# Four-layer transformer mix, fp32: tail-only zeroing of the expert rows, and a batch-by-batch order in layers 1 and 2

**Profiler page.** One profiled execution on the slowest core, in us unless ns is written; L12 is line 12 of the kernel. 1 busy time (PEld: TensorE's weight loads), 2 busy tenths in 40 slices (PEclk: granted clock), 3 DMA queues, 4 the chain that ended last, 5 costly groups with the idle time before them and its releaser, 6 DMA issues.

```text
span 1709.7 us, 18390 instructions
## 1 busy us (share of the span) xinstructions
PE 1348.7 (79%) x6484; PEld 1133.6 (66%) x6484; DVE 1066.1 (62%) x1879; ACT 551.8 (32%) x872; POOL 722.4 (42%) x342
## 2 busy tenths in 40 slices
PE   5479799999798388835979888987899888976628
PEld 4379678699686387734757676766677667755416
DVE  6149765659764254426866433388658965996984
ACT  2120221310311266621425344433552344332001
POOL 3122011542002555555623334376647564753562
PEclk9759887889696699976989999999999999996858
DMA  7990000220000488852301222212121212200001
GB/s 288 412 412 32 13 25 22 92 85 25 1 0 31 153 240 249 250 163 69 105 25 64 69 103 74 82 67 74 56 80 68 81 63 85 68 13 25 25 19 42
DMA packets 57787, 164.64 MB, mean 96 GB/s; under 512 B 6480, under 2 KB 26208, under 8 KB 57568
## 3 DMA queue, kind: packets, MB, share of 16 engines
q1 hardware_dynamic: 42992, 112.48, 20.4%
q10 hardware_dynamic: 10096, 38.40, 5.7%
q0 software_dynamic: 4608, 12.59, 2.2%
HBM read 109.97 MB, written 53.48 MB: 96 GB/s over the span
## 4 chain that ended last, share of the span: by engine, by line
PE 19%; DVE 16%; POOL 8%; issue 7%; ACT 4%; DMA 0%; DVEq 0%; POOLq 0%; ACTq 0%
PE bank L348 6%; PE bank L352 6%; PE bank L351 6%; POOL w_lo L537 4%; DVE G L370 3%; ACT w_hi L1240 2%; DVE bank L1827 2%; POOL VW L370 2%; DVE acc L1851 2%; DVE F L1851 1%; DVE hid_lo L1781 1%; PE bank L932 1%; DVE acc L1983 1%; DVE G L1765 0%; POOL acc L497 0%
## 5 line engine op out<-in xcount | busy, mean ns | idle before, releaser
L537 POOL TENSOR_TENSOR w_lo<-raw,w_hi 128x1536 fp32r<-128x1536 f32 x48 | 168.7, 3515 | 284.6 <-ACT w_hi L1240 262.5
L348 PE MATMUL bank<-x_hi,w_hi 128*128 128x512 f32 (+1 forms) x560 | 224.6, 401 | 63.1 <-POOL w_lo L537 38.6
L351 PE MATMUL bank<-x_lo,w_hi 128*128 128x512 f32 (+1 forms) x560 | 216.2, 386 | 0.0
L352 PE MATMUL bank<-x_hi,w_lo 128*128 128x512 f32 (+1 forms) x560 | 215.5, 385 | 0.0
L482 POOL TENSOR_TENSOR w_lo<-raw,w_hi 128x1024 fp32r<-128x1024 f32 (+2 forms) x57 | 140.7, 2469 | 121.4 <-ACT w_hi L1086 119.6
L348 PEld LDWEIGHTS bank<-x_hi,w_hi 128*128 128x128 f32 x560 | 112.5, 201 | 95.4 <-POOL w_lo L537 49.2
L348 PE MATMUL bank<-hid_hi,w_hi 128*128 128x512 f32 x328 | 131.9, 402 | 31.3 <-DVE hid_lo L1457 19.6
L479 POOL CAST w_hi<-raw 128x1024 fp32r<-128x1024 f32 (+2 forms) x21 | 23.3, 1110 | 268.0 <-issue 200.2
L351 PE MATMUL bank<-hid_lo,w_hi 128*128 128x512 f32 x328 | 129.9, 396 | 0.0
L352 PE MATMUL bank<-hid_hi,w_lo 128*128 128x512 f32 x328 | 129.5, 395 | 0.0
L352 PEld LDWEIGHTS bank<-x_hi,w_lo 128*128 128x128 f32 x560 | 111.9, 200 | 20.4
(11 more groups left out here) (396 smaller groups left out, 3612.2 us busy)
## 6 DMA issues: line engine op xcount, KB each, us to landing
raw<-in_skill SPq DMA_DIRECT2D x32, 768.0 KB, 4.2
xs<-we_hi ACTq DMA_DIRECT2D x7, 3072.0 KB, 31.5
raw<-in_l1e SPq DMA_DIRECT2D x38, 513.0 KB, 4.5
xs<-we_hi ACTq DMA_DIRECT2D x5, 2560.0 KB, 28.6
raw<-in_shared SPq DMA_DIRECT2D x16, 768.0 KB, 4.2
base<-xs SPq DMA_DIRECT2D x38, 256.0 KB, 3.5
ys<-F SPq DMA_DIRECT2D x38, 256.0 KB, 4.8
K<-in_l3e SPq DMA_DIRECT2D x16, 512.0 KB, 3.5
```

The source lines that it names most:

```text
L348: i = nc.tensor.matmul(out, sh, mh, start=first, stop=False)
L351: nc.tensor.matmul(out, sh, ml, start=False, stop=False)
L352: return nc.tensor.matmul(out, sl, mh, start=False, stop=last)
L537: nc.gpsimd.tensor_tensor(w_lo[n % W3_SLOTS][:], raw[n % 2][:], w_hi[n % W3_SLOTS][:].bitcast(F32), ALU.subtract).then_inc(w_ready.sem, 1)
```

**Old kernel.**

| | us |
|---|---|
| median of 3 runs | 1705.32 |
| lowest, highest | 1702.97, 1709.03 |
| the profiled execution, its own time | 1711.46 |
| its span in the profile | 1709.7 |

**Task.**

```python
x = x + _L0_ffn_ref(_L0_cond_ref(x, ...))      # x is (4, 512, 256) fp32: 4 batches of 512 tokens
x = x + _L1_ffn_ref(_L1_cond_ref(x, ...))
x = x + _L2_ffn_ref(_L2_cond_ref(x, ...))
x = x + _L3_ffn_ref(_L3_cond_ref(x, ...))

def _L1_ffn_ref(x, router_W, router_b, sW1, sb1, sW2, sb2, eW1, eb1, eW2, eb2):   # E = 15, K = 3
    shared = relu(xt @ sW1 + sb1) @ sW2 + sb2
    probs = softmax(xt @ router_W + router_b)
    top_p, top_i = top_k(probs, 3)
    cw = zeros((n, 15)).at[arange(n)[:, None], top_i].set(top_p)
    h = relu(einsum('nd,edh->neh', xt, eW1) + eb1)
    ye = einsum('neh,ehd->ned', h, eW2) + eb2
    return shared + einsum('ned,ne->nd', ye, cw)

def _L2_cond_ref(x, w, W_base, b_base, As, Bs):
    return x @ W_base.T + b_base + 2 * einsum('bter,eor,be->bto', einsum('btc,erc->bter', x, As), Bs, w)
```

**Modification.** Each expert's region grows by 256 slots. The twelve zero stores of the whole array are dropped. After the last pair's placement VectorE writes the end of each expert's rows to `tails`, and SyncE (8 experts) and ScalarE (7) each store 256 zero rows behind it. SyncE waits for these stores before it reads the first tile. The shared expert's down products move behind the placement of both batches, and the tile table moves ahead of the adding of layer 1's result to `xT`. In the router of layer 1 and in the first steps of layer 2 each batch goes through its steps before the other, on TensorE, ScalarE and VectorE.

```diff
-REGION1 = BATCH * T
-ROWS1 = ROUTED * REGION1 + (ROUTED - 1) * SLOTS1
+REGION1 = BATCH * T + SLOTS1
+ROWS1 = ROUTED * REGION1
...
+        zeros = we_hi[:, 0:2 * D]
+        tails = sb("tails", [P, ROUTED], U32)
...
+        def zero_tail(engine, e):
+            end = engine.value_load(tails[0:1, e:e + 1], min_val=0, max_val=ROWS1 - SLOTS1)
+            engine.dma_start(slots1(A["xs"], end), zeros.bitcast(F32).rearrange("p (s d) -> p s d", s=2)
+                             ).then_inc(zeroed.sem, 16)
...
 # SyncE, ahead of the tiles
+            sp.wait_ge(*tails_ready(0, 1))
+            for e in range(ZERO_SP):
+                zero_tail(sp, e)
             sp.wait_ge(*tab_ready(0, 1))
+            sp.wait_ge(*zeroed(0, ROUTED))
             sp.wait_ge(*scattered(PAIRS - 1, 2 * NT * TOP1))
...
 # ScalarE, behind the second pair's last router step
+            act.wait_ge(*tails_ready(0, 1))
+            for e in range(ZERO_SP, ROUTED):
+                zero_tail(act, e)
...
 # ScalarE, in the first pair's layer 0
-            def zero_slots(n):
-                lo, hi = (ROWS1 // ZERO_ROWS * (n + i) // ZERO_PIECES for i in range(2))
-                dst = A["xs"].rearrange("(r p a) d -> p r (a d)", p=P, a=4)[:, lo:hi]
-                act.dma_start(dst, we_hi[:].bitcast(F32).unsqueeze(1).broadcast_to([P, hi - lo, CWE])
-                              ).then_inc(zeroed.sem, 16)
...
-                            if it == 0:
-                                zero_slots(4 * cc + 2 * u + ml)
...
-                        if it == 0:
-                            zero_slots(8 + 2 * u + m)
...
 # TensorE, layer 1 (before: all of each step for both u)
+                cond1(0)
+                cond1_rows(0)
+                cond1(1)
+                logits1(0)
+                cond1_rows(1)
+                logits1(1)
+                wh, wl = weights(g0 + C_SHARED)
+                shared_up(0)
+                rank(0)
+                shared_up(1)
+                rank(1)
+                for u in U:
+                    pe.wait_ge(*sh_lo(it, 2 * u + 2))
+                    ...   # shared down products; before, these stood ahead of both ranks
...
 # VectorE, layer 1
+                for u in U:
+                    ...   # h_lo of u, then its rows (hrow)
+                    if u == 1:
+                        choose(0)
+                    logits_in(u)
+                choose(1)
+                place_rows(0)
+                place_rows(1)
+                for u in U:
+                    for m in range(KD):
+                        dve.wait_ge(*sh_hi(it, 2 * u + m + 1))
+                        v.tensor_tensor(hid_lo[u][:, m, :], B(u, m)[:], hid_hi[u][:, m, :].bitcast(F32),
+                                        ALU.subtract).then_inc(sh_lo.sem, 1)
+                tmp = [acc[u][:].rearrange("p t d -> p (t d)") for u in U]
+                if it == PAIRS - 1:
+                    tile_table()
...
+                def tile_table():
+                    v.tensor_copy(tails[:], cnt[:, 1:E1]).then_inc(tails_ready.sem, 1)
+                    ...   # the table as before, with `since` set to 0 for tiles past the last expert
...
 # VectorE, layer 2 (TensorE and ScalarE likewise)
                 for u in U:
                     if it == 0:
                         combine(u)
-                for u in U:
                     for m in range(KD):
                         dve.wait_ge(*accT_ready(it, 2 * u + m + 1))
                         step(v.tensor_tensor(xT[2 * it + u][:, m, :], xT[2 * it + u][:, m, :], B(u, 2 + m)[:], ALU.add))
                     split_x(2, u)
-
-                for u in U:
                     dve.wait_ge(*hA_hi(it, u + 1))
...
-                for u in U:
                     for m in range(KD):
                         dve.wait_ge(*l2c_hi(it, 2 * u + m + 1))
```

More of the change, by code:

```diff
@@ L61 @@
 Y_LAG = 5
-ZERO_ROWS, ZERO_PIECES = 4 * P, 12
+ZERO_SP = 8
 def l2_chunk(it, c):
@@ L225, in build @@
         idx_tiles = sig("idx_tiles", 0)
+        tails_ready = sig("tails_ready", 0)
         zeros_made, zeroed = (sig("zeros_made", 0), sig("zeroed", 0, 16))
@@ L404, in store_y @@
                              ).then_inc(y_out[j % 4].sem, 16)
+            sp.wait_ge(zeros_made.sem, 1)
+            sp.wait_ge(*tails_ready(0, 1))
+            for e in range(ZERO_SP):
+                zero_tail(sp, e)
             sp.wait_ge(*tab_ready(0, 1))
+            sp.wait_ge(*zeroed(0, ROUTED))
             sp.wait_ge(*scattered(PAIRS - 1, 2 * NT * TOP1))
@@ L486, in scatter @@
                 u, t, j = n // (NT * TOP1), n // TOP1 % NT, n % TOP1
-                if it == 0 and n == 0:
-                    pool.wait_ge(*zeroed(0, ZERO_PIECES))
                 if n % (NT * TOP1) == 0:
@@ L707, in _, with cond1 @@
                         mm.then_inc(oproj0.sem, 1)
-                for u in U:
+                def cond1(u):
                     pe.wait_ge(*wbot_ready(it, u + 1))
@@ L717, in _, with cond1_rows @@
                         mm.then_inc(l1c_ready.sem, 1)
+                def cond1_rows(u):
                     for tp in range(2):
@@ L725, in _, with logits1 @@
                         mm.then_inc(rows_ready.sem, 1)
-                for u in U:
+                def logits1(u):
                     pe.wait_ge(*l1c_h(it, 2 * u + 2))
-                    pe.wait_ge(*rows_sb(it, 2 * u + 2))
+                    pe.wait_ge(*rows_sb(it, 2 * u + 1))
                     for t in range(NT):
@@ L735, in _, with shared_up @@
                     mm.then_inc(l1_logits.sem, 1)
-                wh, wl = weights(g0 + C_SHARED)
-                for u in U:
+                def shared_up(u):
                     for m in range(KD):
@@ L744, in _, with rank @@
                     mm.then_inc(sh_up.sem, 1)
[L745 to L753, removed]
+                def rank(u):
                     pe.wait_ge(*l1_mask(it, u + 1))
+                    pe.wait_ge(*rows_sb(it, 2 * u + 2))
                     for t in range(NT):
@@ L764, in _ @@
                     mm.then_inc(rank_ready.sem, 1)
+                cond1(0)
[12 more added lines that the diff above has]
+                    for m in range(KD):
+                        for k in range(KD):
+                            cols = slice(512 + D * k + P * m, 512 + D * k + P * m + P)
+                            mm3(B(u, m)[:], wh[:, cols], wl[:, cols], hid_hi[u][:, k, :], hid_lo[u][:, k, :],
+                                k == 0, False)
                 for u in U:
@@ L820, in _ @@
             for it in range(PAIRS):
+                lh, ll = weights(l2_chunk(it, C_L2L))
+                wh, wl = weights(l2_chunk(it, C_L2C))
                 for u in U:
@@ L829, in _ @@
                         mm.then_inc(accT_ready.sem, 1)
-                lh, ll = weights(l2_chunk(it, C_L2L))
-                for u in U:
                     pe.wait_ge(*x2_pair(it, u + 1))
@@ L838, in _ @@
                     mm.then_inc(hA_ready.sem, 1)
-                    if u == 0:
-                        wh, wl = weights(l2_chunk(it, C_L2C))
                     for m in range(KD):
@@ L1069, in _ @@
                 act.dma_start(xT[b][:], A["x"][b]).then_inc(x_in[b].sem, 16)
[L1070 to L1073, removed]
-            def zero_slots(n):
-                lo, hi = (ROWS1 // ZERO_ROWS * (n + i) // ZERO_PIECES for i in range(2))
-                dst = A["xs"].rearrange("(r p a) d -> p r (a d)", p=P, a=4)[:, lo:hi]
-                act.dma_start(dst, we_hi[:].bitcast(F32).unsqueeze(1).broadcast_to([P, hi - lo, CWE])
-                              ).then_inc(zeroed.sem, 16)
+            nc.scalar.activation(zeros, mask1, ACT.Copy, scale=0.0).then_inc(zeros_made.sem, 1)
             def split_hi(g):
@@ L1581, in _, with chosen, logits_in @@
                     split_x(1, u)
[L1583 to L1588, removed]
-                RE = slice(1, E1)
[L1590 to L1597, removed]
+                RE = slice(1, E1)
+                iota = row("iota", E1 - 1).unsqueeze(1).broadcast_to([P, NT, E1 - 1])
+                def chosen(dst, u, j):
+                    return v.tensor_tensor(dst[u][:, :, RE], iota, bc(i8f[u][:, :, j], E1 - 1), ALU.is_equal)
+                def logits_in(u):
                     dve.wait_ge(*l1_logits(it, u + 1))
@@ L1603, in _, with choose @@
                                     ALU.subtract).then_inc(l1_exp_in.sem, 1)
-                for u in U:
+                def choose(u):
                     dve.wait_ge(*l1_exp(it, u + 1))
[L1606 to L1627, removed]
+                    step(v.tensor_reduce(st[u][:, 1, :], pe_[u][:, :, RE], AX.X, ALU.add))
@@ new lines, in choose @@
+                    step(v.reciprocal(st[u][:, 2, :], st[u][:, 1, :]))
+                    step(v.tensor_tensor(pe_[u][:, :, RE], pe_[u][:, :, RE], bc(st[u][:, 2, :], E1 - 1), ALU.mult))
+                    for t in range(NT):
+                        last = v.max(m8[u][:, t, :], pe_[u][:, t, RE])
```

(90 more changed lines are left out.)

**Outcome.** Change in run time: -2.7%.

| | us |
|---|---|
| median of 4 runs, changed kernel | 1659.7 (1653.94 to 1665.7) |
| kernel before beside it, 4 runs | 1706.61 (1702.97 to 1709.03) |
| ratio | 0.9733, 95% interval 0.9692 to 0.9774 |
| profiled execution, its own time and its span | 1654.2 and 1652.4 |
| granted TensorE clock, profiled executions | 0.872 before, 0.889 after |

The change makes the kernel faster by 2.7%.

The account below looks back on a forecast made before the run. The prediction took the kernel, where the change acts, as bound twice by waits and not by arithmetic. It summed 1705.3 - 40 - 6 + 1 = 1660 us, layer 2's gain 3 and loss 3 cancelling, with a range of 1645 to 1676 us.

Parts of the forecast that it names:

- Term 1: First pair, first SiLU to layer 0's gate softmax: taking away all twelve zero stores on ScalarE's queue saves about 40 us.
- Term 2: Before layer 1's expert tiles: working batch by batch brings the first batch's indices about 9 us earlier; 6 us gained.
- the way to the other side: Tail stores land some 30 us after scatters, serial order costs 15 us: about 1711 us; slower by over 0.3%: 0.02.
- Term 3: First pair: the shared expert's second half waits for both placements on VectorE; 1 us lost.
- Term 4: Layer 2: first pair uses the gap between its gathers, gain 3 us; second pair loses its batches' overlap, loss 3 us.

**Why the prediction of 1660 us was right, though three of its terms missed.**

**The main cause.** The twelve large zero stores of the first pair, 34,304 KB in all, were issued by ScalarE between its SiLUs, its squares and its roundings of weights. From the fifth on an issue took 1.2 to 20.5 us, and meanwhile ScalarE only finished what it had taken up before. The stretch from the first SiLU to the exponentials of layer 0's gate took 95.1 us, and 53.5 us with the change. With the zeroing alone changed, and layers 1 and 2 in the old order, the kernel took 1667.66 us beside 1708.42 us before. The waits in this stretch of the kernel before show the chain (engine, tile and line, what it waited for: us in total, times, longest):

```profile
POOL w_lo L482 <- ACT w_hi L1086: 61.0, 4, 22.4
ACT w_hi L1086 <- issue: 33.4, 3, 19.8
DVE F L1450 <- ACT acc L1099: 23.9, 2, 17.4
PE bank L348 <- DVE hid_lo L1457: 19.6, 2, 16.3
PE bank L348 <- DVE h_lo L1462: 11.6, 2, 6.9
```

ScalarE was idle behind its own issues for 51.4 us in all. GpSimd waited for weights that ScalarE rounds, VectorE for its SiLUs, and TensorE 31.2 us for the low parts that VectorE makes. None of the waits in this stretch ends on a transfer, though the weight loads were slow. The busy times of the stretch, in the kernel before:

```profile
26.00:122.00 96.00, 59.92 (x252) 52.43 (x250) 32.87 (x84) 20.48 (x29) 21.27 (x8) 0.74 1.02 407
```

and in the changed kernel:

```profile
25.60:79.20 53.60, 52.13 (x251) 46.58 (x249) 32.44 (x82) 20.13 (x28) 21.83 (x8) 0.87 0.37 128
```

Of the 42.4 us that went, 34.6 were idle time of TensorE. Its busy time for the same matmuls fell as well, from 59.9 to 52.1 us; the granted clock was 0.74 with the gaps and 0.87 without them. VectorE, ScalarE and GpSimd were busy for as long as before.

**Term 1, the stores: 40 us forecast, 41.6 us measured. Right.** The prediction compared the first pair with the second, which runs the same instructions without stores, and said that the others wait while ScalarE is held at the issue. This mechanism is the true one, and not the traffic. With the same twelve stores moved behind the gate's exponentials, where ScalarE has next to no work, the kernel took 1671.29 us, although all bytes were still written, at up to 416 GB/s. ScalarE was then held for 72 us in a stretch of 134.9 us, and with the zeroing alone changed, without these stores, that stretch took 134.6 us.

The Trainium skill, page "DMA: Bandwidth & Descriptors", section "Issuing engines are not separate DMA queues", says that transfers started by different engines share the same 16 DMA engines and interleave. The trace agrees: from the sixth store on, weight loads on SyncE's queue landed in 7.4 to 9.6 us beside them, and in 3.3 to 4.8 us in the second pair. The same section says that the time to initiate a DMA is usually small relative to the DMA itself. Here it was small for the first four stores (0.4 to 0.9 us), but up to 20.49 us behind them, against some 30 us from issue to landing. For an issue behind several large stores the measurement decides: it is then engine time.

**Term 2, the router ahead of the tiles: 6 us forecast, 13.5 us measured. Mis-sized.** The prediction said that the first batch's indices come 9 us earlier, because its ranks no longer wait for the second batch's choices and for the shared expert's down products, and kept 6 us of it, for the tail stores and for the shared expert that now waits. From the split (VectorE takes the low part of the second batch's x) to these indices it was 37.4 us before and 23.8 us after, so they came 13.6 us earlier. With the shared expert's down products put back ahead of the placement 10.6 us of this were lost. The tail stores took nothing back. They go out on ScalarE's and SyncE's queues, not on the scatters' queue. ScalarE's last one was issued at 500.7 us, and the longest landing of any transfer on `xs` was 4.8 us, so they had landed by 505.5 us. The last scatter was only issued at 504.83, and the first tile was read 3.76 us later, as long behind it as before. The 24 scatters, one every 1.27 us on GpSimd, are the chain here, and the whole stretch moved with the time of the first index. So the way to the other side that the prediction named, tail stores that land 30 us after the scatters, did not come about (its sum, 1705.3 - 40 + 45, is also 1710 us and not 1711).

**Term 3, the first pair's router: 1 us loss forecast, 1.9 us gain measured. Wrong in its sign, by little.** The prediction feared that the shared expert would wait for both placements on VectorE. TensorE does wait for the low parts of the shared expert, 4.5 us in the second pair by the trace, yet the first pair's stretch is 55.0 us against 56.9. With the down products back ahead of the placement it is 57.4 us, so the gain comes with that order. How it comes about no run shows.

**Term 4, layer 2: gain 3 and loss 3 forecast, loss of 0.9 and 7.2 us measured. Wrong.** The prediction said that the first pair uses the gap between its two gathers and the second loses the overlap of its batches. In the first pair the gap is filled with the first batch's steps, but VectorE then begins to combine the second batch 16 us after it has combined the first and not 10, because the first batch's steps now stand ahead of it in VectorE's program. In the second pair both batches are ready at once. The chain of a batch (VectorE splits x, TensorE multiplies, ScalarE rounds, VectorE takes the rest) now runs alone, and TensorE waits 10.8 us for `x_lo` instead of 1.7 us. With layer 2's old order in the changed kernel the second pair's chain took 21.5 us, and 28.4 us with the new order on the same chip. The times are 1652.47 and 1657.12 us, but both ratios to the kernel before are 0.9682, so what this order costs the whole kernel is not settled by them.

**The sum** came out right, 1660 us forecast and 1659.7 us measured, and this closeness is luck. Terms 2 and 3 gave 10.4 us more than forecast. Term 4 cost 8.1 us more, and the tiles, for which the prediction had no term, 2.7 us. Only the first term, which is the largest, was right for its own reason.

**What stays open.** The tiles took 174.9 and 175.2 us in the two profiles of the changed kernel and 175.5 us with layer 2's old order, but 172.2 us before and 173.0 to 173.4 us in the three kernels that keep the shared expert ahead of the placement. No run isolated these 2 us. Open too is why the two stretches of layer 0's attention, whose code didn't change, were 4.5 and 4.7 us longer in the profile of the kernel before.

**What to carry to other kernels.**

Read what an engine's own DMA issues cost it. Here a line of ACTq that took 20 us, and ScalarE idle "<-issue" behind it, showed an engine held at the issue. Try to move such issues to where that engine has nothing to do before you cut the bytes: here the move alone gave 37 of the 51 us by which the changed kernel was faster on the same chip. If a program runs the same code twice and only one pass carries the suspect, the difference of the two passes is a forecast (40 us, measured 41.6). Put the result that starts a long serial chain, here the scatters, ahead of work that nobody waits for yet: this gave 10.6 us, and going batch by batch at most another 3.0. Where both batches were ready together, going batch by batch took away their overlap and cost 7 us (28.7 us for 21.5).

**What the runs showed of the hardware that was not expected.**

- Stores of 2,560 to 3,072 KB from ScalarE's queue: the first four, 2.7 to 4.2 us apart, were issued in 0.4 to 0.9 us each, and the later ones held the engine. Issued back to back, twelve of them held it for 72 us, with a DMA share of 1.01 and 400 GB/s meanwhile.
- With a DMA share of 0.71 and 281 GB/s the attention steps of the first pair took 134.9 us, and 134.6 us with a share of 0.07. The same steps differ by some 4 us between kernels that have no such stores in them (130.3 to 134.6 us).
- The granted clock over the same instructions was 0.88 in the profile of the kernel before and 0.90 to 0.91 in that of the changed kernel, and a stretch of 130 us was 4.5 us longer with the lower one, while TensorE's busy time was the same within 1 us. Compare the spans of two profiles by stretches before you explain a few microseconds.
